# A two-layer graph network on one core: the last step of each layer cut to 384 nodes, and the second layer's first loads moved ahead of the first layer's last store

### Which function is being tuned?

```python
def _edgeconv(x, src, dst, wa, ba, g, be, rm, rv, wb, bb):
    x_i = x[dst]
    x_j = x[src]
    m = jnp.concatenate([x_i, x_j - x_i], axis=-1)
    m = jax.nn.relu(m @ wa.T + ba)
    m = (m - rm) * (g * jax.lax.rsqrt(rv + BN_EPS)) + be
    m = m @ wb.T + bb
    return jax.ops.segment_sum(m, dst, num_segments=x.shape[0])
...
h = _edgeconv(x, src, dst, w1a, b1a, g1, be1, rm1, rv1, w1b, b1b)
h = jax.nn.relu(h)
h = h / jnp.maximum(jnp.linalg.norm(h, axis=-1, keepdims=True), NORM_EPS)
return _edgeconv(h, src, dst, w2a, b2a, g2, be2, rm2, rv2, w2b, b2b)
...
x = _layernorm(x + _L0_gnn_ref(x, edge_index, ...), axis=-1)
```

### What was edited?

The last step of each layer takes only the last 384 nodes, as one half: one load, one residual load and one store of 192 KB, two gathers instead of four, and half of the columns or tiles in every operation (`halves(i)`); it overlaps step 129 by 224 nodes instead of 608. In the second layer's last step ScalarE normalises two of the three tiles and VectorE one. The residual rows of the second layer's steps 0 and 1 are loaded at the first layer's step 28, and the node rows of the second layer's steps 2 and 3 are issued right behind the first layer's last store, without the wait for it (a wait for the stores of the first layer's steps 2 and 3 stands in its place). The diff is quoted with one line of context.

```diff
--- before.py
+++ after.py
@@ -73,7 +73,7 @@
     assert SETS == 5 and SET_STEPS == 32 and N <= FLAG
-    OVERLAP = STEPS * STEP - N
+    OVERLAP = LAST * STEP + SUB - N
     assert OVERLAP % 2 == 0
@@ -83,6 +83,18 @@
         return t[bass.ds(node0(i), STEP), :].rearrange("(s p t) c -> p s (t c)", s=HALVES, t=TILES)
+
+    def last_rows(t):
+
+        return t[N - SUB:N, :].rearrange("(p t) c -> p (t c)", t=TILES)
+
+    def is_last(i):
+
+        return isinstance(i, int) and i == LAST
+
+    def halves(i):
+
+        return range(1 if is_last(i) else HALVES)
@@ -284,7 +296,7 @@
-            eng.wait_ge(L["stored"][0], loads(LAST) + 16)
+            eng.wait_ge(L["stored"][0], loads(LAST))
             eng.wait_ge(L["stored"][1], loads(LAST - 1))
@@ -338,7 +350,10 @@
                     sp.wait_ge(L["xt_ps"], (i - 1) * HALVES)
-                sp.dma_start(x_in[:, slot, :, :], rows_of(IN[L.n], i)).then_inc(L["x_loaded"][slot], 16)
+                if is_last(i):
+                    sp.dma_start(x_in[:, slot, 0, :], last_rows(IN[L.n])).then_inc(L["x_loaded"][slot], 16)
+                else:
+                    sp.dma_start(x_in[:, slot, :, :], rows_of(IN[L.n], i)).then_inc(L["x_loaded"][slot], 16)
@@ -363,14 +378,18 @@
+                    for i in range(2, 4):
+                        sp.wait_ge(layers[0]["stored"][i % 2], loads(i))
+                        load(L, i, i % 2)
                     all_stored(sp, layers[0])
-                def load_residual(i, slot, s):
+                def load_residual(L, i, slot, s):
                     if exists(i, 2):
                         sp.wait_ge(L["z_read"][s], i - 1)
-                    sp.dma_start(res_in[:, slot, s, :], rows_of(x, i)[:, s, :]).then_inc(L["res_loaded"][2 * slot + s], 16)
+                    rows = last_rows(x) if is_last(i) else rows_of(x, i)[:, s, :]
+                    sp.dma_start(res_in[:, slot, s, :], rows).then_inc(L["res_loaded"][2 * slot + s], 16)
@@ -380,26 +399,22 @@
                     sp.wait_ge(L["stored"][1], loads(LAST - 1))
-                    for s, made in enumerate(("out_begun", "out_made")):
-                        sp.wait_ge(L[made], 1 if L.n == 0 and s == 0 else STEPS)
-                        sp.dma_start(rows_of(OUT[L.n], LAST)[:, s, :],
-                                     y_out[:, 0, s * TILES:(s + 1) * TILES, :].rearrange("p t c -> p (t c)")
-                                     ).then_inc(L["stored"][0], 16)
+                    if L.n == 1:
+                        sp.wait_ge(L["out_begun"], STEPS)
+                    sp.wait_ge(L["out_made"], STEPS)
+                    sp.dma_start(last_rows(OUT[L.n]),
+                                 y_out[:, 0, 0:TILES, :].rearrange("p t c -> p (t c)")).then_inc(L["stored"][0], 16)
                     if L.n == 1 and exists(i, 1):
-                        for s in range(HALVES):
-                            load_residual(i + 1, 1 - slot, s)
+                        for s in halves(i + 1):
+                            load_residual(L, i + 1, 1 - slot, s)
                     if exists(i, lag):
-                if L.n == 1:
-                    for i in range(2):
-                        for s in range(HALVES):
-                            load_residual(i, i, s)
-                for i in range(2, 5):
+                for i in range(2 + 2 * L.n, 5):
                     load(L, i, i % 2)
@@ -410,13 +425,16 @@
                             load_all((i - 14) // 2)
+                    for i in range(2):
+                        for s in range(HALVES):
+                            load_residual(layers[1], i, i, s)
                 with sp.Fori(first, LAST - 6, 2) as i:
                 if L.n == 0:
-                    sp.wait_ge(L["xt_ps"], STEPS * HALVES)
+                    sp.wait_ge(L["xt_ps"], STEPS * HALVES - 1)
                     sp.wait_ge(L["stored"][0], loads(0))
@@ -508,7 +526,7 @@
                         all_stored(pool, layers[0])
-                    gather(i, i % 2, range(2) if L.n == 1 and i < 2 else range(4))
+                    gather(i, i % 2, (0, 2) if i == LAST else range(2) if L.n == 1 and i < 2 else range(4))
                     if L.n == 0 and i in (8, 10, 12):
@@ -587,15 +605,15 @@
-                    pe.wait_ge(L["rows_gathered"][slot], slot_loads(i, slot) * 4)
-                    for k in range(4):
+                    pe.wait_ge(L["rows_gathered"][slot], slot_loads(i, slot) * 4 - (32 if is_last(i) else 0))
+                    for k in (0, 2) if is_last(i) else range(4):
                         last = nc.tensor.transpose(ps_g[:, k * SLOTS:(k + 1) * SLOTS], gathered[:, slot, k, :], ident[:])
                     pe.wait_ge(L["x_loaded"][slot], slot_loads(i, slot))
-                    for s in range(HALVES):
+                    for s in halves(i):
                         if exists(i, 1):
@@ -608,16 +626,17 @@
                         pe.wait_ge(L["mrest_made"], i)
-                    pre = ps_e[:, 0:HALVES * SLOTS]
-                    nc.tensor.matmul(pre, wr_t[:, n, :], g_t[:, slot, 0:2 * SLOTS], start=True, stop=False)
-                    nc.tensor.matmul(pre, wd_t[:, n, :], g_t[:, slot, 2 * SLOTS:], start=False,
+                    width = len(halves(i)) * SLOTS
+                    pre = ps_e[:, 0:width]
+                    nc.tensor.matmul(pre, wr_t[:, n, :], g_t[:, slot, 0:width], start=True, stop=False)
+                    nc.tensor.matmul(pre, wd_t[:, n, :], g_t[:, slot, 2 * SLOTS:2 * SLOTS + width], start=False,
                                      stop=True).then_inc(L["pre_ps"], 1)
                         pe.wait_ge(L["act_made"], i)
-                    for s in range(HALVES):
+                    for s in halves(i):
                         pe.wait_ge(L["xh_made"], i * HALVES + s + 1)
@@ -632,9 +651,9 @@
                                      v_rows[:, n:n + 1, :].to_broadcast([128, HALVES, C]), start=True, stop=False)
-                    for s in range(HALVES):
+                    for s in halves(i):
                         last = nc.tensor.matmul(ps_e[:, (2 + s) * C:(3 + s) * C], msg_t[:, slot, s * SLOTS:(s + 1) * SLOTS],
-                                                wp[:, n, :], start=False, stop=(s == HALVES - 1))
+                                                wp[:, n, :], start=False, stop=(s == halves(i)[-1]))
                     last.then_inc(L["mout_ps"], 1)
@@ -644,7 +663,7 @@
                     elif n == 1:
-                        pe.wait_ge(layers[0]["z_read"][s], STEPS)
+                        pe.wait_ge(layers[0]["z_read"][s], STEPS - s)
@@ -654,7 +673,7 @@
                     if s == 0:
-                        pe.wait_ge(L["onehot_made"], i * 2 + 2)
+                        pe.wait_ge(L["onehot_made"], i * 2 + len(halves(i)))
                         pe.wait_ge(L["mout_made"], i + 1)
@@ -744,8 +763,6 @@
                 edge_sums(LAST, 0, 0)
-                node_sums(LAST, 0, 1)
-                edge_sums(LAST, 0, 1)
@@ -815,7 +832,8 @@
                     act.wait_ge(L["u_ps"], i + 1)
-                    nc.scalar.activation(act_t[:, slot, :].rearrange("p (s c) -> p s c", s=HALVES), ps_u[:, :, 0:SUB],
+                    k = len(halves(i))
+                    nc.scalar.activation(act_t[:, slot, 0:k * SUB].rearrange("p (s c) -> p s c", s=k), ps_u[:, 0:k, 0:SUB],
                                          ACT.Relu, bias=bias).then_inc(L["act_made"], 1)
@@ -835,6 +853,15 @@
                                              bias=eps_col[:, 0:1]).then_inc(L["root_made"], 1)
+
+                def normalise_last():
+
+                    act.wait_ge(L["rinv_made"], STEPS)
+                    act.wait_ge(L["stored"][0], loads(LAST - 2))
+                    for t in range(2):
+                        last = nc.scalar.activation(y_out[:, 0, t, :], y_sum[:, 0, t, :], ACT.Identity,
+                                                    bias=shift[:, 0, t:t + 1], scale=rinv[:, 0, t:t + 1])
+                    last.then_inc(L["out_begun"], 1)
@@ -884,14 +911,13 @@
                     relu_out(LAST, 0, 0)
-                    relu_out(LAST, 0, 1)
                     root_of(LAST, 0)
                     root_of(LAST, 0)
-                    normalise(LAST, 0, range(TILES))
+                    normalise_last()
@@ -1167,7 +1193,8 @@
                     mark(0)
-                    mark(1)
+                    if not is_last(i):
+                        mark(1)
                     dve.wait_ge(L["mmid_made"], i + 1)
@@ -1178,7 +1205,7 @@
                                                       1.0, 0.0, ALU.mult, ALU.add, sumsq[:, slot, t:t + 1])
-                    if s == 1:
+                    if s == halves(i)[-1]:
                         last.then_inc(L["stats_made"], 1)
@@ -1198,13 +1225,13 @@
                         last = V.bn_stats(stats[:, slot, t, :], y_sum[:, slot, t, :])
-                    if s == 1:
+                    if s == halves(i)[-1]:
```

(18 more changed lines are left out.)

### Where does the old version spend its time?

The page is one execution under the profiler, slowest core; times in us unless marked ns, Lnnn a source line. Parts: engine busy times, 40 slices in busy tenths (PEclk is TensorE's granted clock), DMA queues, the critical chain, the costliest instruction groups (busy, mean ns, idle before and its releaser), DMA issues.

```text
span 1634.6 us, 47116 instructions
## 1 busy us (share of the span) xinstructions
PE 1576.4 (96%) x14502; PEld 1524.7 (93%) x14502; DVE 1429.8 (87%) x5960; ACT 1325.4 (81%) x3147; POOL 1028.2 (63%) x1074
## 2 busy tenths in 40 slices
PE   2899999999999999999979999999999999999997
PEld 2899999999999999999969999999999999999997
DVE  7798889988898988988848888999899899989898
ACT  1577777777777777777748999999999999999998
POOL 2776667666676667666636666666666666666662
PEclk7999999999999999999989999999999999999999
DMA  2566655655555555555547777778777777777875
GB/s 54 158 205 184 187 179 173 182 178 175 173 181 178 178 170 174 177 179 179 163 138 222 242 241 245 241 244 246 245 244 243 237 245 246 243 241 244 246 240 182
DMA packets 218050, 330.97 MB, mean 202 GB/s; under 512 B 32171, under 2 KB 200365, under 8 KB 217988
## 3 DMA queue, kind: packets, MB, share of 16 engines
q1 hardware_dynamic: 183811, 259.51, 48.1%
q0 software_dynamic: 34176, 70.80, 17.4%
HBM read 227.17 MB, written 103.02 MB: 202 GB/s over the span
## 4 chain that ended last, share of the span: by engine, by line
PE 86%; DMA 4%; issue 3%; DVE 3%; POOL 2%; ACT 1%; DVEq 0%; POOLq 0%; ACTq 0%
PE ps_z L651 19%; PE ps_u L625 15%; PE ps_z L661 14%; PE ps_x L602 10%; PE ps_g L592 7%; PE ps_e L636 7%; PE ps_e L612 6%; PE ps_e L613 6%; POOL gathered L497 2%; DMA gathered<-in_x_dram,edge_idx 2%; PE ps_e L633 2%; DMA gathered<-h_dram,edge_idx 1%; ACT y_out L846 1%; DVE packed L992 0%; DVE found L987 0%
## 5 line engine op out<-in xcount | busy, mean ns | idle before, releaser
L497 POOL DMA_INDIRECT gathered<-in_x_dram,edge_idx x524 | 518.3, 989 | 273.6 <-issue 139.5
L497 POOL DMA_INDIRECT gathered<-h_dram,edge_idx x524 | 495.2, 945 | 298.0 <-PE ps_g L592 149.9
L651 PE MATMUL ps_z<-wp,act_t 128*128 128x128 f32 x3144 | 395.6, 276 | 1.8 <-DVE y_sum L1196 0.9
L651 PEld LDWEIGHTS ps_z<-wp,act_t 128*128 128x128 f32 x3144 | 372.9, 192 | 2.5 <-issue 1.4
L625 PE MATMUL ps_u<-x_part,wl_part 128*128 128x384 f32 x1572 | 369.9, 370 | 2.2 <-ACT x_part L794 1.4
L846 ACT ACTIVATE y_out<-y_sum,shift,rinv 128x128 f32<-128x128 f32 x783 | 327.7, 484 | 0.9 <-DVE shift L1244 0.9
L661 PE MATMUL ps_z<-msg_part,onehot 128*128 128x128 bf16 x4716 | 306.4, 219 | 0.0
L625 PEld LDWEIGHTS ps_u<-x_part,wl_part 128*128 128x128 f32 x1572 | 285.1, 189 | 16.7 <-ACT x_part L794 1.7
L818 ACT ACTIVATE act_t<-ps_u,cols 128x768 f32<-128x768 f32 x262 | 235.2, 898 | 75.0 <-PE ps_u L625 73.4
L661 PEld LDWEIGHTS ps_z<-msg_part,onehot 128*128 128x128 bf16 x4716 | 286.1, 98 | 3.1
L1148 DVE TENSOR_TENSOR x_part<-ps_x,x_part 128x384 fp32r<-128x384 f32 x524 | 264.6, 546 | 2.3 <-ACT x_part L794 2.3
(11 more groups left out here) (131 smaller groups left out, 1974.4 us busy)
## 6 DMA issues: line engine op xcount, KB each, us to landing
x_in<-in_x_dram SPq DMA_DIRECT2D x131, 384.0 KB
x_in<-h_dram SPq DMA_DIRECT2D x131, 384.0 KB
res_in<-in_x_dram SPq DMA_DIRECT2D x262, 192.0 KB
h_dram<-y_out SPq DMA_DIRECT2D x130, 384.0 KB
out_dram<-y_out SPq DMA_DIRECT2D x130, 384.0 KB
gathered<-in_x_dram,edge_idx POOLq DMA_INDIRECT x524
gathered<-h_dram,edge_idx POOLq DMA_INDIRECT x524
all_next_i<-in_dst_dram SPq DMA_DIRECT2D x2, 242.2 KB
```

The lines of the kernel that those rows point to most:

```text
L497: nc.gpsimd.indirect_dma_start(out=gathered[:, slot, k, :], out_offset=None, in_=table, in_offset=bass.IndirectOffsetOnAxis(ap=edge_idx[:, ...
L651: nc.tensor.matmul(ps_z[0:PN, s, t * C:(t + 1) * C], act_t[:, slot, at:at + PN], wp[:, n, :], start=(t == 0), stop=False)
```

### How fast was the old version?

| | |
|---|---|
| time, median of 3 runs | 1633.94 us (1630.97 to 1635.16) |
| profiled execution: its own time, and its span | 1636.39 us, 1634.6 us |
| mean granted TensorE clock | 0.986 |
| PE, DVE, ACT, POOL busy, share of the span | 96%, 87%, 81%, 63% |
| chain that ended last | PE 86%, DMA 4%, issue 3%, DVE 3%, POOL 2%, ACT 1% |
| PE first products: L625 | 1572 matmuls, 369.9 us |
| PE first products of edges: L612, L613 | 158.2 us, 156.8 us |
| PE transposes of nodes and edges: L602, L592 | 219.5 us, 159.0 us |
| PE second products of edges: L636 | 160.7 us |

### Faster or slower?

Run time stayed within half a per cent, down by 0.34%.

The changed kernel takes 1627.88 us (median of 7 runs, 1625.34 to 1629.51) against 1633.94 us: 6.1 us less, ratio 0.9966 with a 95% interval of 0.9957 to 0.9976. The time lies in the predicted range, 1.9 us above the predicted one.

A forecast was written before the change was run, and what follows sets the result against it. The prediction took the kernel as bound by TensorE in its steady steps, unchanged, with gains only at the layers' ends: 3 + 2 + 3 = 8 us, 0.5%, giving 1626 us, range 1620 to 1632.

The forecast's parts named there:

- the end of layer one: End of layer one: the last store, 2.00 us, lands some 3 us earlier, and the gathers start that much earlier.
- the gathers: Start of layer two: the gather releasing TensorE lands in 3.5 to 4 us instead of 5.84, 2 us more gained.
- the end of the launch: End of layer two: shorter products, the last root, one ScalarE tile less and one store instead of two give 3 us.
- TensorE's products ahead of the last sums: Last step of each layer: about 2.3 us fall away; about 2 us reach layer one's end, since TensorE leads there.
- The smaller last normalisation and square sums: End of layer one: half of these (1.03 us for two) and the second store add about 1 us.
- TensorE's shorter products: End of the launch: about 1.5 us gained from the first products.
- The prediction's next step: End of the launch: the last root, at 1629.18, can't come before step 129's normalisation ends, 1628.54: 0.6 us.
- the tile less on ScalarE: End of the launch: one tile less (0.4 of 1.26 us) and one store instead of two give 0.8 us more.
- The way to a slower end: Moved node loads, 384 KB each, delay the last store and gathers by several microseconds: about 1640 us; chance of slower 0.04.

### Why was the prediction right, and where its terms were not?

The kernel got 6.1 us faster, 1627.88 us against 1633.94. The largest cause is that fewer direct loads are in the DMA queues with the second layer's first gathers: from the first of these gathers to TensorE's first use of their rows it took 7.13 us before and 3.86 after. The rest is the shorter last step, 1.3 us at the end of layer one and 1.0 at the end of the launch. The load moves alone made the kernel 3.1 us faster (ratio 0.9982, 0.9973 to 0.9991), the shorter step alone 1.3 us (0.9993, 0.9984 to 1.0002).

The prediction gave 1626 us from three terms: 3 us at the end of layer one, 2 at the gathers, 3 at the end of the launch. Its places were right and all three sizes were off: 3.7 us too much at the two ends, 1.3 too little at the gathers. That the sum came within 2 us owes something to luck, as the errors partly cancel.

**The gathers: 2 us predicted, 3.3 measured.** The prediction took the gather that releases TensorE from 5.84 us to 3.5 or 4; it lands in 2.57. Before, four residual loads of 192 KB and two node loads of 384 KB were issued at 837.23 to 840 us, around the gathers, 1536 KB in all. The moved bytes and shares by queue in the window from 841 to 843 us of the kernel before (q1 is SyncE's, q0 GpSimd's):

```profile
q1 hardware_dynamic: 477, 0.68, 96.1%
q0 software_dynamic: 13, 0.02, 2.5%
```

The gathers' packets hardly moved while SyncE's did. The Trainium skill, "DMA: Bandwidth & Descriptors", section "Issuing engines are not separate DMA queues", says that transfers issued by different engines end up on the same 16 DMA engines and interleave there. The trace agrees on the sharing: 96.1% and 2.5% of the 16 engines' time in that window.

Putting back one of the two groups of loads shows what each move is worth. With the residual loads alone put back it took 6.10 us to TensorE's first use of the rows, with the node loads alone put back 3.84, with both 7.64, with neither 3.86. The node loads are in the queues shortly ahead of the gathers even where they are moved (issued at 831.25 and 831.94 us, the first gather at 833.52). So these 768 KB cost nothing that shows, and 768 KB of residual loads on top of them cost 2.2 to 3.8 us. The prediction gave the relief to both moves; once the residual loads were gone, the node loads' move showed no gain here.

The packets of the traces suggest why. Where direct loads run on, the gather lands just behind the last packet of SyncE's queue: that packet ended at 844.57 us before and the gather landed at 845.11; with both groups put back it was 840.78 and 841.38, with the residual loads 840.00 and 840.37. With the node loads alone put back SyncE's packets ended at 835.95, and the gather landed at 836.78, 2.55 us from its issue; in the changed kernel they ended 1.8 us ahead of the landing, and the gather took 2.57. By these traces what counts is when the direct loads are through. No run has the residual loads near the gathers without the node loads, so whether 768 KB of residual loads alone would cost anything is not shown.

**The end of layer one: 3 us predicted, 1.3 measured.** Three steps failed. First, the prediction halved the busy time of TensorE's products ahead of the last sums, 2.3 us, and took 2 of it to the end because TensorE leads there. In the trace step 129's products of node messages start 826.44 - 815.63 = 10.81 us behind those of step 127 before, and 821.72 - 812.43 = 9.29 after, 1.5 less; here a product with half the columns didn't take half the time (the two pairs of edge products, lines 612 and 613 before and 631 and 632 after, take 0.44 and 0.39 us instead of 0.60 and 0.59). Second, from there on TensorE no longer leads. The timeline of the changed kernel:

```profile
822.50 0.96 DVE L1247 TENSOR_TENSOR y_out<-z_relu,rinv 128x768 f32<-128x768 f32 x1
...
823.38 0.42 DVE L1193 TENSOR_TENSOR msg_rest<-ps_e,msg_part 128x256 f32<-128x256 f32 x1
...
823.83 0.42 ACT L829 ACTIVATE msg_part<-msg_rest 128x256 bf16<-128x256 f32 x1 [0.91 <-DVE msg_rest L1193]
...
824.15 0.85 ACT L844 ACTIVATE z_relu<-ps_z 128x384 f32<-128x384 f32 x2
```

The last step's messages stand behind a normalisation of 768 columns on VectorE, ScalarE waits 0.91 us for them, and only then takes step 129's sums. At step 129's normalisation 1.15 us of the gain are left (831.14 - 815.63 against 826.79 - 812.43). The smaller last normalisation and square sums gave 1.1 us, where the prediction had put 1 us for them and the second store together: the last results come 2.26 us sooner (19.55 to 17.29). Third, the last store overlaps step 129's rows and waits for its store, and the results lie for 1.08 us. The prediction left this wait out, though it stood in the code. With the wait taken out, at the price of three more transfers, the layer's end came 0.63 us sooner. So the wait is part of the loss, as shown; in that run SyncE still issued the four parts of step 129's store until the last store went out at 829.80, 0.41 us behind its results.

**The end of the launch: 3 us predicted, 1.0 measured.** Of the 1.5 us that the prediction took from TensorE's shorter products 0.3 arrived: step 129's normalisation starts 11.26 us behind step 128's products of node messages (1615.72 - 1604.46) instead of 11.58 (1626.12 - 1614.54). ScalarE leads there: it normalises eleven tiles of steps 127 and 128 in one go, 4.33 us in both kernels, and starts on them 6.61 us behind the same products before (1621.15) and 6.29 after (1610.75). The prediction's next step held: the last root (the square root of the last step's variances) can come no earlier than the end of step 129's normalisation, and it stood right behind it (1618.04, with 1615.72 + 2.42 = 1618.14 by the rounded lines) and gained 1.06 us in all. The last results come 1.45 us sooner, 0.39 of it from the tile less on ScalarE, and the launch ends 1.02 sooner. The prediction left out that their store waits 0.9 us for step 129's.

With that wait taken away and 160 rows of step 129's second half left unstored, the store was issued 0.92 us sooner, but the launch ended only 0.29 sooner. In the changed kernel the store's packets were through at 1622.2 us. Without the wait most were through by 1626.4, but a thin row followed until 1627.0. The packets by queue in that run (packets, MB, share of the 16 engines' time; q14 is a queue of instructions), from 1625.60 to 1626.45 us and from 1626.45 to 1627.10:

```profile
q1 hardware_dynamic: 135, 0.18, 58.0%
q14 instruction: 1, 0.01, 5.0%
```

```profile
q1 hardware_dynamic: 9, 0.01, 5.1%
```

The nine last packets of the store came one after the other from 1626.52, just as an instruction packet of 8 KB ended that had run for 0.68 us (1625.85 to 1626.53). In the changed kernel such a packet ran from 1621.04 to 1621.42, ahead of the store's first packet at 1621.46. Where step 129's rows went out in four transfers instead, the last store was issued 0.87 us sooner and the end didn't move either, and the same is seen: an instruction packet until 1623.55, then nine store packets until 1624.23. The trace doesn't name the DMA engine of a packet; that these packets shared one with the instruction packet is a reading of their times. In all eight traces the launch ends 1.3 to 1.4 us behind the store's last packet. By that the wait is worth about 0.9 us where no such packet stands in the way (an estimate: 1626.4 + 1.35 is 18.1 us behind step 128's products, instead of 19.04).

**The way to a slower end** was that the moved node loads would hold up the last store and the gathers. They did not: the store of 192 KB took 1.90 us with them behind it, 1.88 with all loads put back, and the gather 2.57.

### What carries over to other kernels?

Work taken from the last step of a phase is worth what the chain of all engines lets through: at both ends here 1.5 to 2.3 us less work and earlier results became 1.0 to 1.3 us, since another engine's program order and an overlapping store stood behind. Look first at what shares the queues with the transfer that the next phase waits for, and when it is through: 768 KB of loads that could have come any time earlier, on top of 768 KB of others, cost that transfer 2.2 to 3.8 us. When two profiles differ by more than the medians, measure each stretch from a fixed point in its own trace, and add up only those stretches.

### What did the runs show of the hardware that was not expected?

One group of 768 KB of direct loads issued 0.8 us ahead of the gathers left the landing of the one that TensorE waits for where it was (2.55 us against 2.57), while with a second group of 768 KB it was 6.34: the loss does not grow evenly with the bytes. With such loads in the queues the gather landed 0.4 to 0.8 us behind SyncE's last packet (five traces), and the first group alone was through before that mattered. At the end of the launch, in both runs without the wait, nine packets of the last store came 0.6 to 0.8 us behind its others, right behind an instruction packet of 8 KB, and the launch ended 1.3 to 1.4 us behind them. Single gathers also come late in the middle of a layer: in the chains of waits of these traces some take 4.5 to 7.9 us, at other steps in other executions. Why is open; the two profiled executions of before and after differ by some 5 us in those stretches.
